# Softmax over groups of 8 blocks in place of 16 in the two layers of a graph network

### What does this kernel compute?

```python
def _layer(h, efeat, src, dst, W1, b1, W2, b2, W3, b3):
    m = (h[src] + efeat) @ W1 + b1
    score = jnp.sum(h[dst] * m, axis=-1)
    smax = segment_max(score, dst);  smax = where(isfinite(smax), smax, 0.0)
    w = jnp.exp(score - smax[dst])
    denom = segment_sum(w, dst)
    wsum = segment_sum(w[:, None] * m, dst)
    neigh = wsum / jnp.maximum(denom, 1e-30)[:, None]
    self_msg = where((deg == 0)[:, None], h @ W3 + b3, h @ W2 + b2)
    x = self_msg + neigh
    return jnp.where(x >= 0, x, x * NEG_SLOPE)

h = _layer(node_feats, ...l0);  h = _layer(h, ...l1)
x = layernorm(x + h);  x = layernorm(x + hyperbolic_sum(x, edges))
```

### What does the change do?

GB is set to 8 inside the layers, so STEP and SUM, which are made from it, are 10 and 17 in place of 18 and 25. The group tiles (`same`, `sw`, `low`, `ex`) keep two places, now chosen by the group's number modulo 2; the columns of `acol`, `place` and `sc` go by the group's place in the ring of 32 blocks (four groups). A group's tiles have 8 partitions in place of 16. The rest of the kernel keeps GB = 16.

```diff
@@ -1087,6 +1087,7 @@
     ident, iota_n, lane = (consts[n] for n in ("ident", "iota_n", "lane"))
     starts, flag, loc = tab["starts"], tab["flag"], tab["loc"]
 
+    GB = 8
     TILE = 22
     SUM = GB + 9
     AHEAD = 5
@@ -1225,8 +1226,8 @@
 
                 def load_same(first):
 
-                    b = first.slot // GB
-                    if first.exists(RING):
+                    b = first.slot // GB % 2
+                    if first.exists(2 * GB):
 
                         wait_apart(sp, s_tot, first.group_count(GB, -1))
                     sp.dma_start(same[:, b, :, :], d["same"][bass.ds(first.number, GB), :, :]).then_inc(s_same[b], 16)
@@ -1351,42 +1352,42 @@
 
                 def upward(first):
 
-                    b = first.slot // GB
+                    b = first.slot // GB % 2
                     dve.wait_ge(s_evS, first.group_count(GB))
-                    dve.wait_ge(s_same[b], first.dma_count())
+                    dve.wait_ge(s_same[b], first.dma_count(slots=2 * GB))
                     V.tensor_tensor_scan(c1[:, :], same[:, b, 1, 0:W], sw[:, b, :], -1e30, ALU.add, ALU.max).then_inc(s_up, 1)
 
                 def peaks(first):
 
-                    b = first.slot // GB
+                    b = first.slot // GB % 2
                     dve.wait_ge(s_up, first.group_count(GB))
                     V.tensor_tensor_scan(c2[:, ::-1], same[:, b, 1, W:0:-1], c1[:, ::-1], -1e30, ALU.add, ALU.max).then_inc(s_peak, 1)
 
                 def below_peak(first):
-                    b = first.slot // GB
+                    b = first.slot // GB % 2
                     dve.wait_ge(s_peak, first.group_count(GB))
                     V.tensor_tensor(low[:, b, :], sw[:, b, :], c2[:, :], ALU.subtract).then_inc(s_max, 1)
 
                 def running(first):
-                    b = first.slot // GB
+                    b = first.slot // GB % 2
                     dve.wait_ge(s_exp, first.group_count(GB))
                     V.tensor_tensor_scan(c1[:, :], same[:, b, 0, 0:W], ex[:, b, :], 0.0, ALU.mult, ALU.add).then_inc(s_run, 1)
 
                 def totals(first):
 
-                    b = first.slot // GB
+                    b = first.slot // GB % 2
                     dve.wait_ge(s_run, first.group_count(GB))
                     V.tensor_tensor_scan(tot[:, ::-1], same[:, b, 0, W:0:-1], c1[:, ::-1], 0.0, ALU.mult, ALU.max).then_inc(s_tot, 1)
 
                 def normalise(first):
-                    b = first.slot // GB
+                    c = first.slot // GB * GB
                     turned = lambda k: pS[0:LANES, W + k * 2 * GB:W + (k + 1) * 2 * GB]
                     dve.wait_ge(s_AT, first.group_count(GB))
                     V.tensor_scalar(inv[:, 0, :], turned(1), 1e-30, None, ALU.max).then_inc(s_inv, 1)
                     dve.wait_ge(s_inv, first.group_count(GB, 0) * 2 + 1)
                     V.reciprocal(inv[:, 1, :], inv[:, 0, :]).then_inc(s_inv, 1)
                     dve.wait_ge(s_inv, first.group_count(GB, 0) * 2 + 2)
-                    V.tensor_tensor(acol[:, :, b * GB:(b + 1) * GB], turned(0).rearrange("p (j g) -> p j g", j=2),
+                    V.tensor_tensor(acol[:, :, c:c + GB], turned(0).rearrange("p (j g) -> p j g", j=2),
                                     inv[:, 1, :].rearrange("p (j g) -> p j g", j=2), ALU.mult).then_inc(s_acol, 1)
 
                 def spread(n):
@@ -1489,25 +1490,25 @@
                     A_.activation(u[:, v % 2, :], pO[v % 2][:, P:2 * P], ACT.Identity, scale=has[:, n.number:n.number + 1]).then_inc(s_own, 1)
 
                 def scores_out(first):
-                    b = first.slot // GB
+                    b = first.slot // GB % 2
                     act.wait_ge(s_ST, first.group_count(GB))
-                    if first.exists(RING):
+                    if first.exists(2 * GB):
 
                         act.wait_ge(s_max, first.group_count(GB, -1))
                     A_.copy(sw[:, b, :].rearrange("g (p j) -> g p j", j=2), pS[0:GB, 0:W].rearrange("g (j p) -> g p j", j=2)).then_inc(s_evS, 1)
 
                 def exponentials(first):
-                    b = first.slot // GB
+                    b = first.slot // GB % 2
                     act.wait_ge(s_max, first.group_count(GB))
                     A_.activation(ex[:, b, :], low[:, b, :], ACT.Exp).then_inc(s_exp, 1)
 
                 def places(first):
 
-                    b = first.slot // GB
+                    c = first.slot // GB * GB
                     if first.exists(RING):
 
                         act.wait_ge(s_A, first.count(GB - RING))
-                    A_.copy(place[:, :, b * GB:(b + 1) * GB], loc[:, :, bass.ds(first.number, GB)]).then_inc(s_place, 1)
+                    A_.copy(place[:, :, c:c + GB], loc[:, :, bass.ds(first.number, GB)]).then_inc(s_place, 1)
 
                 def body(n):
                     for step, after in ((scores_out, STEP), (places, STEP + 1)):
@@ -1588,18 +1589,18 @@
                     last.then_inc(s_O, 1)
 
                 def scores_T(first):
-                    b = first.slot // GB
+                    c = first.slot // GB * GB
                     blocks = NB - first.number if isinstance(first.q, int) and first.number + GB > NB else GB
                     pe.wait_ge(s_sc, (first + (blocks - 1)).count())
                     if first.exists(GB):
 
                         pe.wait_ge(s_acol, first.group_count(GB, 0))
                     for j in range(2):
-                        last = T.transpose(pS[0:GB, j * LANES:(j + 1) * LANES], sc[:, j, b * GB:(b + 1) * GB], ident[0:LANES, 0:LANES])
+                        last = T.transpose(pS[0:GB, j * LANES:(j + 1) * LANES], sc[:, j, c:c + GB], ident[0:LANES, 0:LANES])
                     last.then_inc(s_ST, 1)
 
                 def weights_T(first):
-                    b = first.slot // GB
+                    b = first.slot // GB % 2
                     wait_apart(pe, s_tot, first.group_count(GB))
                     for k, row in enumerate((ex[:, b, :], tot[:, :])):
                         for j in range(2):
```

### What did one profiled run look like?

How to read it: one execution, slowest core, us unless ns; L and a number is a source line. 1 busy time by engine, 2 the same in 40 slices (tenths; PEclk the granted TensorE clock), 3 DMA queues, 4 the chain that set the end, 5 groups by cost and what they waited for, 6 DMA issues and landing times. The chain is left out here.

```text
span 3300.1 us, 74384 instructions
## 1 busy us (share of the span) xinstructions
PE 2295.8 (70%) x16370; PEld 1917.0 (58%) x16370; DVE 2736.5 (83%) x14060; ACT 1275.2 (39%) x5090; POOL 2121.7 (64%) x2385
## 2 busy tenths in 40 slices
PE   2699999999867999999989344444441565555542
PEld 1488888888746888888878211111120554554541
DVE  6399999999964998999988679999992597878877
ACT  0345444444424444544444013312330244453535
POOL 1888777777328888887880057777775776666630
PEclk9999999999988999999999655555555777787766
DMA  1688888888637888888875153344322778687764
GB/s 37 182 242 237 230 232 230 233 238 239 164 96 213 235 237 236 241 231 238 239 217 144 34 181 121 122 150 156 122 90 77 198 188 223 187 227 197 208 174 114
DMA packets 601941, 607.18 MB, mean 184 GB/s; under 512 B 115571, under 2 KB 544805, under 8 KB 595355
## 3 DMA queue, kind: packets, MB, share of 16 engines
q1 hardware_dynamic: 548826, 523.48, 54.1%
q0 software_dynamic: 52672, 78.97, 10.0%
HBM read 419.48 MB, written 182.65 MB: 182 GB/s over the span
## 5 line engine op out<-in xcount | busy, mean ns | idle before, releaser
L1967 PE MATMUL r_p<-r_xg,r_A 128*128 128x128 f32 x2352 | 393.3, 337 | 369.4 <-DVE r_A L1839 369.3
L1800 POOL DMA_INDIRECT r_xa<-xtab,r_idx x392 | 450.1, 1148 | 240.5 <-issue 112.5
L1967 PEld LDWEIGHTS r_p<-r_xg,r_A 128*128 128x128 f32 x2352 | 362.3, 243 | 400.6 <-DVE r_A L1839 400.3
L597 POOL DMA_INDIRECT src_sorted<-p_rec,p_pos x392 | 408.8, 1043 | 241.0 <-DVE p_rec L655 161.4
L1289 POOL DMA_INDIRECT q_hs<-h,q_idx x392 | 429.8, 1096 | 198.4 <-DMA q_idx<-in_src_dram 130.2
L1565 PE MATMUL q_pX<-q_hb,q_onehot 128*96 128x128 f32 x3128 | 487.5, 279 | 65.7 <-DVE q_prod L1348 62.5
L1399 DVE TENSOR_SCALAR q_A<-iota_n,q_place,q_acol 96x128 f32<-96x128 f32 x1564 | 518.6, 382 | 0.0
L1289 POOL DMA_INDIRECT q_hs<-in_x_dram,q_idx x392 | 409.6, 1045 | 156.8 <-DMA q_idx<-in_src_dram 90.2
L1586 PE MATMUL q_pO<-q_m,q_A 97*128 97x128 f32 (+1 forms) x3128 | 482.6, 276 | 0.0
L1580 PE MATMUL q_pO<-q_w,q_hT 128*128 128x256 f32 x1564 | 475.0, 386 | 2.5 <-DVE q_pre L1406 1.3
L1472 ACT COPY q_mt<-q_pM 128x128 f32<-128x128 f32 (+1 forms) x784 | 208.6, 266 | 683.8 <-PE q_pM L1553 677.7
(11 more groups left out here) (274 smaller groups left out, 4928.9 us busy)
## 6 DMA issues: line engine op xcount, KB each, us to landing
q_m<-g SPq DMA_DIRECT2D x782, 96.0 KB
h<-q_o SPq DMA_DIRECT2D x194, 256.0 KB
q_eg<-in_edge_attr_dram SPq DMA_DIRECT2D x96, 512.0 KB
g<-q_mt SPq DMA_DIRECT2D x96, 512.0 KB
r_xg<-xs SPq DMA_DIRECT2D x196, 198.0 KB
q_rows<-rows SPq DMA_DIRECT2D x196, 192.0 KB
xtab<-p_a SPq DMA_DIRECT2D x12, 2112.0 KB
xs<-r_xa SPq DMA_DIRECT2D x48, 528.0 KB
```

Source lines behind the costliest of these rows:

```text
L597: pool.indirect_dma_start(out=d["src", "recs"], out_offset=bass.IndirectOffsetOnAxis(ap=pos[:, j:j + 1], axis=0), in_=rec4[:, j, :], in_of ...
L1800: pool.indirect_dma_start(out=xa[0:p, r, c, :], out_offset=None, in_=xtab, in_offset=bass.IndirectOffsetOnAxis(ap=idx[0:p, r, c:c + 1], ax ...
L1967: last = nc.tensor.matmul(pR[k][:, h * P:(h + 1) * P], A[:, k, j, h * P:(h + 1) * P], xg[:, k, j, 0:P], start=(j == 0), stop=(j == SJ - 1))
```

### How fast was the old version?

| | |
|---|---|
| time, median of 3 (us) | 3289.81 (3286.77 to 3291.78) |
| the profiled execution's own time / span (us) | 3301.86 / 3300.1 |
| mean granted TensorE clock | 0.814 |
| busy share of the span: TensorE, VectorE, ScalarE, GpSimd | 70%, 83%, 39%, 64% |
| DMA | 607.18 MB, mean 184 GB/s |

### What was predicted before the run?

VectorE was taken to set the pace inside both layers, TensorE close behind. The terms 82 + 40 + 5 - 16 gave +111 us, so 3400 us, between 3360 and 3445, with 0.88 on slower by over 0.2%.

### Did it help?

Slower: a run takes 1.6% more time than it did.

| | before | after |
|---|---|---|
| time, median of 4 (us), lowest and highest | 3288.29 (3282.03 to 3291.78) | 3338.32 (3337.8 to 3347.63) |
| ratio, 95% interval | | 1.0161 [1.0137, 1.0185] |
| the profiled execution's own time / span (us) | 3301.86 / 3300.1 | 3347.63 / 3345.9 |
| VectorE busy (us) | 2736.5 | 2853.0 |
| TensorE busy (us) | 2295.8 | 2339.5 |

The direction was forecast, the size was not: 50 us where 111 were forecast, and 3338 lies under the range that began at 3360.

What follows compares the result with a forecast made beforehand.

Steps and rivals of the forecast that it cites:

- 48 more groups at 3.4 us make 163 us of VectorE work: Both layers: 24 more groups each, scans and subtraction 2.9 us plus small steps 0.5 us a group, 163 us on VectorE.
- In the first layer VectorE is 97% busy, so all 82 us are paid: First layer: VectorE busy 290.05 of 300 us, so its whole 82 us of new work should lengthen the layer.
- In the second layer half fits into idle time, 40 us are paid: Second layer: VectorE idles 28 us in 300, some 78 us in pieces; half of 82 us fits, 40 charged.
- TensorE's small transposes, 5 us: Both layers: TensorE's extra small transposes for the added groups, charged at 5 us in all.
- The shorter drains give back 16 us: End of each layer: drain 8 turns shorter at about 1 us a turn, two layers, about 16 us saved.
- No new wait, and the sum gives nothing for buffers that come free earlier: Both layers: step dependences keep their distances in turns, so no new wait; block buffers free 8 turns earlier, nothing credited.

### Why the direction was right and the size twice too large

The main cause of the slowdown is VectorE's own work for the additional groups: 24 more groups a layer, each with four scans along 192 elements that cost nearly the same for 8 rows as for 16 (648 ns against 684 for the last of them). Running VectorE's steps for a group (the scans, a subtraction and three small normalising steps) a second time in the unchanged kernel, with everything else as it was, made it 1.7% slower; groups of 8 without the shorter distance between a block's scores and its weighted sum made it 2.0% slower; and the change, with the shorter drains, 1.6%. A stretch below is the time from a layer's first scores to its last, and the drain is what follows in the layer, when its last blocks are only finished.

- *48 more groups at 3.4 us make 163 us of VectorE work.* The price of an instruction was right (the eight of a group last 3.45 us together), the sum was not: VectorE's busy time grew by 117 us over the whole span (2736.5 to 2853.0). A duration in the profile runs on into the next instruction: a scan of 0.59 us that began at 499.58 us was followed by the next instruction at 500.10. At 0.07 us for each of eight instructions, 48 groups lose an estimated 27 us of the sum in this way. The old groups' small steps became a little cheaper too, the reciprocal most (349 to 249 ns). The Trainium skill, page "Perfetto Trace Analysis", section "Optimizing Scalar/DVE Operations", puts VectorE's access overhead at about 60 ns an instruction on SBUF, and says that the profiled latency shows about twice that, as the write-acknowledgement half overlaps with the next instruction; this trace agrees, with an overlap of about 0.07 us.
- *In the first layer VectorE is 97% busy, so all 82 us are paid.* This step failed. The 97% came from the densest 300 us; over the whole stretch VectorE was busy for 756 of 800 us. 73 us of work came into the stretch, some 8 of them from blocks that used to be finished in the drain; 50 lengthened the layer and idle time fell from 44 to 21 us. That idle time is what took the rest: with VectorE's steps a second time in the unchanged kernel 65 us of work were paid with 43, and with a third time, when only 24 us of idle time were left, 61 us were paid with 58.
- *In the second layer half fits into idle time, 40 us are paid.* Mis-sized too: 21 us. VectorE had 102 us idle there, and its steps alone, run twice, put 57 us of work in for 5 us of time. That VectorE sets the pace in both layers was half right: in the second it doesn't by itself, and TensorE is busy for 748 of its 794 us. With both engines' steps doubled the layer grew by 14 us.
- *TensorE's small transposes, 5 us.* About right: run twice alone, 6 us (0.06% to 0.33% of the time). The 5 us were not worked out from a row, so the hit is luck in part.
- *The shorter drains give back 16 us.* Right in time: the second layer's drain went from 28.8 to 20.5 us and the first layer's end by about as much. The work in them moved into the stretches (VectorE does 15.5 us less in the drains) and found idle time there, as the stretches with 25 and with 17 turns differ by no more than 5 us; that it would have to go somewhere was not in the sum. All in all the distance is worth about 15 us: groups of 8 with the weighted sum still 25 turns behind the scores took that much more than groups of 8 with 17 turns and a stricter wait for a window's buffer on the same chip (3363.38 and 3348.48 us).
- *No new wait, and the sum gives nothing for buffers that come free earlier.* Held: with the wait for a window's buffer made as strict as before the kernel was 1.0154 times the kernel before, against 1.0161 without.

So the mechanism, VectorE's work for more groups, held, and the terms for the two layers were mis-sized: 82 + 40 us where the stretches show 50 + 21, TensorE's part included. The last 3 to 7 us of the second layer, which VectorE's and TensorE's steps run twice do not make up, were not settled.

### What carries over to other kernels?

Where an instruction's time goes by the free axis alone, as with these scans, halving the rows of a group doubles its fixed work; weigh that against what the shorter pipeline saves, which here was the drain and nothing else that the runs could show. To price new work on a busy engine, take its idle time over the whole stage and not over the densest window, and let the first of the new work go into it: here, with 44 us of idle in 800, the first 65 us were paid with 43, and the next 61 us almost whole. Read added work as busy time in the trace and don't add up durations, where neighbouring instructions overlap: 117 us and not 163. And ask of a shorter drain where its work goes.

### What did the runs show of the hardware that was not expected?

More VectorE work made an instruction of GpSimd slower, as the profile gives it. Its addition of gathered node rows to edge features (128x128, mean over 784) lasted 526 ns before and 583 ns after; with VectorE's group steps twice in the unchanged kernel it lasted 576 ns, with three times 617 ns, and with only TensorE's steps twice 524 ns. It did not become the limit here: TensorE waited for it 9.8 us in the first layer's stretch before and 7.6 us after.

Neither VectorE nor TensorE paid in full for new work in the first layer, where both were busy to the same share (755.85 and 754.34 us of 800): 65 us more for VectorE alone cost 43 us, and TensorE's six transposes a group, with its busy time up by 15 us (754.34 to 769.52), cost 8 us in one trace. Whether the two shares, two thirds and a half, really differ is not shown.
